# Loading the x2 rows of the last three sets of a graph kernel into the ring of products

## The chip, the cores and the metric

The kernel runs on one core of one Trainium2 chip. The metric is the device time of one execution, in microseconds (us). The time before is the median of three runs. All rows of a trace below come from one profiled execution, with times in us from the first instruction.

## The reference, cut to what matters

A graph of 6250 nodes with 96 features and 106250 edges, sorted by target node, goes through two layers.

```
h     = gelu(x @ W_pre + b_pre)
aggr  = segment_sum(h[src] * edge_attr, dst)
x1    = x + aggr
x2    = layernorm(x + x1 + gelu(gelu(x1 @ W1 + b1) @ W2 + b2))

deg   = max(number of edges into the node, 1)
msgs  = (x2 @ W_lin.T + b_lin)[src] * deg[src]**-0.5 * deg[dst]**-0.5
out   = layernorm(x2 + relu(segment_sum(msgs, dst) + x2 @ W_root.T + b_root))
```

The last line is what the change is about: each node's x2 row is needed twice, once to form the second layer's products and once more at the very end, as the term that is added ahead of the last layernorm.

## The kernel before, in words

**First layer.** The edges are handled in 167 units of 5 tiles of 128 edges (the last unit has one tile of 10 edges). For each unit GpSimd (POOL) issues five indirect DMAs that gather rows of h from a table in HBM into one of 8 places of the tile `gath` (line 917). SyncE (SP) loads the edges' attributes into `edg`. VectorE (DVE) multiplies both into one of 5 places of the ring of products `msg` (line 1364; a place is 5 tiles of 97 words per partition, 96 features and a word that holds 1), and TensorE (PE) sums products by target node through one-hot matrices (line 1577). The last matmul of each group of units raises `s_seg`; when it stands at `GROUPS`, nothing reads `msg` any more.

**Between the layers.** The nodes go in 14 chunks through the dense steps (`step0`, phases 0 to 15). In phase 11 SP stores a chunk's x2 rows from `xr` to the tensor `x2_hbm` in HBM (line 819); the store's landing raises `s_xr` by 16. `xr` has rows of 97 words, as `msg` has.

**Second layer.** The edges of the second layer are handled as blocks of counts: PE multiplies counts by the rows that are to be summed, piece by piece (line 1633), while the gathers of the first layer are still going.

**The end.** The 50 groups of 125 nodes are taken in 11 sets, 0 to 10: nine of 5 groups, then one of 3 and one of 2 (`SETS`). A set goes through `step1`, phases 0 to 7:

- phases 0 to 2, PE: turn the sums so that nodes lie on partitions, and add the last chunks' counts (lines 1694, 1716). The last matmul raises `s_aggn`.
- phase 3, DVE: wait for `s_aggn` and for the set's x2 rows (`s_back`), then lines 1232 (`eps_degs`), 1233 (relu and add, in place in the set's x2 rows) and 1238 (statistics, one per group). For sets 0 to 8 POOL works out mean and variance (`mean_and_var`, lines 929 to 938); for sets 9 and 10 DVE does (lines 1246 to 1253).
- phase 4, ACT: square root of the variance (line 1058). Phase 5, DVE: its reciprocal and the shift (lines 1256, 1258).
- phase 6: scale and shift the rows, in place: ACT all groups but one (line 1063), POOL the last one of sets 0 to 8 (line 945), DVE the last one of sets 9 and 10 (line 1263).
- phase 7, SP: wait for phase 6 and store the set, in two DMAs (line 835).

A program at build time writes one list, `order`, and every engine goes through it in that order and picks its own steps. At the end of the list stands, for c = 0, 1, 2, ...: phases 0 to 3 of set c, then 4 and 5 of set c-1, then 6 and 7 of set c-2. So DVE does phase 3 of set 8 ahead of phase 5 of set 7, and ACT does phase 4 of set 8 ahead of phase 6 of set 7.

**The x2 rows of a set** come back by `load_back(n, c)` on SP (line 809). Their place is `back(c)`: one of the 8 places of `gath`. Sets 0 to 7 are loaded as the last 8 units leave their places. Sets 8, 9 and 10 take the places of sets 0, 1 and 2: `REUSED = 3` has SP issue the load of set 8 right after the store of set 3, that of set 9 after the store of set 4, that of set 10 after the store of set 5, each behind a wait that the store of set 0, 1 or 2 has landed (`s_out`).

Of the kernel before, what the change touches and what calls it, by code (L numbers as in the profile page):

```python
# [13 lines left out]
N_NODES, D = 6250, 96  # L14
# [14 lines left out]
GROUPS = WIDE + UNITS - WIDE * GU  # L29
# [9 lines left out]
GS, ES, MS = 8, 4, 5  # L39
# [22 lines left out]
LATER = 2  # L62

AHEAD = 108
ZS = 5

BY_VECTOR = 2

REUSED = 3


WD = 5
# [8 lines left out]
GD = GW * WD  # L81
# [18 lines left out]
SETS = (0, 5, 10, 15, 20, 25, 30, 35, 40, 45, 48, 50)  # L100
FINALS = len(SETS) - 1

ROWS = (slice(0, GD // 16 * 16), slice(GD // 16 * 16, GD))
# [60 lines left out]
def span_chunk(e):  # L164

    return next(c for c in range(CUTS) if FINE[c + 1] * P >= span_end(e))


def phases_of(c):

    return [p for p in range(PHASES[0]) if c < TWO_FROM or p not in (3, 14, 15)]


def schedule():
# [6 lines left out]
    order, pieces, runs = [], [], []  # L181
# [15 lines left out]
    def upto(e):  # L197

        return min(known, CUTS - 2 if e < EAGER_SPANS else CUTS - 1)
# [18 lines left out]
    def pick(u, least):  # L218
        best, most = None, least - 1
        for e in range(SPANS):  # L220
            ready = span_chunk(e) < known or e >= SPLIT
            if ready and stored[2 * e + 1] + 4 <= u:
                gain = FINE[upto(e)] - FINE[summed[e]]
                if gain > most:
                    best, most = e, gain
        return best
# [5 lines left out]
    def next_piece(u, least):  # L232
        if not open_run:
            e = pick(u, least)
            if e is not None:
                while len(waiting) > 2:
                    order.append(("dense", waiting.pop(0)[1]))
                open_run.extend(begin(e))
        if open_run:
            emit_piece(min(u, UNITS))  # L240
# [51 lines left out]
                    credit = min(credit, 2.0 * CT)  # L292
    order += [("add", g) for g in range(GROUPS) if added[g] == ALL_UNITS]
    order += [("load", c) for c in range(FINALS) if c not in LOADED]
    while open_run or pick(2 * ALL_UNITS, 1) is not None:
        next_piece(2 * ALL_UNITS, 1)
    flush(2 * ALL_UNITS)
# [6 lines left out]
    for p in phases_of(CUTS - 1):  # L304
        order.append(("step0", p, CUTS - 1))
        order.extend(("step1",) + step for step in behind.get(p, ()))
    done = [x[2] for x in order if x[0:2] == ("step1", 1)]
    for c in range(FINALS + 2):
        if c < FINALS:
# [12 lines left out]
def build(nc, x, xT_in, src, dst, first, tile_first, tile_rows, edge, edge_tail, W_pre, b_pre, W1, b1, W2, b2,  # L322
          WlinT, b_lin, WrootT, b_root, out):
    with ExitStack() as ctx:
# [3 lines left out]
        def sem(name):  # L328
            return ctx.enter_context(nc.semaphore(name))
# [6 lines left out]
        x2_hbm = nc.dram_tensor("x2_hbm", (NP, D), F32).ap()  # L336
# [59 lines left out]
        msg = sb("msg", [P, MS, UT, D + 1])  # L396
# [108 lines left out]
        s_seg = sem("s_seg")  # L505
# [31 lines left out]
        s_xr = sem("s_xr")  # L537
        s_shipped = sem("s_shipped")

        s_back = [sem(f"s_back{s}") for s in range(GS)]  # L540
        s_aggn = sem("s_aggn")
        s_f = sem("s_f")
        s_shift = sem("s_shift")
# [2 lines left out]
        s_y_pool = sem("s_y_pool")  # L546
        s_out = [sem(f"s_out{s}") for s in range(ZS)]

# [8 lines left out]
        order, pieces, runs, apart = schedule()  # L557
# [49 lines left out]
        def tiles_in(c, cuts=FINE):  # L607
            return cuts[c + 1] - cuts[c]
# [13 lines left out]
        def out_before(n, c):  # L622

            each = 16 * len(ROWS)
            return each * (n // FINALS * len(range(c % ZS, FINALS, ZS)) + c // ZS)

        def back_count(n, c):

            return 16 * (n // FINALS * len(range(c % GS, FINALS, GS)) + c // GS + 1)

        def x_count(n):

# [17 lines left out]
        def place_of(c):  # L650

            return (ALL_UNITS + c) % GS

        def back(c):

            return gath[0:GD, place_of(c) * UT:place_of(c) * UT + tiles_in(c, SETS)]

        def by_rows(tab, c):

            return tab[set_nodes(c), :].rearrange("(t p) d -> p t d", p=GD)  # L660
# [57 lines left out]
        def _(sp):  # L718
# [81 lines left out]
            def load_back(n, c):  # L800

                sp.wait_ge(s_xr, 16 * (n // FINALS * CUTS + chunks_of(c)))
                if c >= GS:
                    sp.wait_ge(s_out[c - GS], out_before(n, c - GS) + 16 * len(ROWS))
                elif n < FINALS:
                    sp.wait_ge(s_msg, ALL_UNITS - GS + c + 1)
                else:
                    sp.wait_ge(s_ladd[1], ALL_UNITS * WINDOWS + 1)
                sp.dma_start(back(c), by_rows(x2_hbm, c)).then_inc(s_back[c % GS], 16)

            def step_0(p, n, c):
                tiles = tiles_in(c)
# [9 lines left out]
                    sp.dma_start(rows_of(table[1], c), z[:, 1, 0:tiles]).then_inc(s_shipped, 16)  # L822

            def step_1(p, n, c):
                if p == 0 and n >= FINALS and c < GS:
                    load_back(n, c)
                if p == 7:
                    sp.wait_ge(s_y, n + 1)
                    if by_vector(c):
                        sp.wait_ge(s_y_rest, of_its_kind(n, c) + 1)  # L830
                    else:
                        sp.wait_ge(s_y_pool, of_its_kind(n, c) + 1)
                    rows = by_rows(out, c)
                    for part in ROWS:
                        sp.dma_start(rows[part], back(c)[part]).then_inc(s_out[c % ZS], 16)
                    if GS + c - REUSED < FINALS and c >= REUSED:
                        load_back(n + GS - REUSED, c + GS - REUSED)

            stores_sent, loaded, ahead = 0, 0, PS
            for item in order:  # L840
# [23 lines left out]
            with sp.If_ne(flag_reg, 0):  # L864
# [8 lines left out]
                again_0(step_0)  # L873
                for s in range(ZS):
                    sp.wait_ge(s_out[s], out_before(FINALS, s))
                again_1(step_1)
                for s in range(ZS):
                    sp.wait_ge(s_out[s], out_before(2 * FINALS, s))
            for s in range(ZS):
                sp.wait_ge(s_out[s], out_before(FINALS, s))  # L880
# [342 lines left out]
        def node_stage_1(dve, p, n, c):  # L1223
            s, tiles = c + 1, tiles_in(c, SETS)
            rows = back(c)
            if p == 3:
                dve.wait_ge(s_aggn, n + 1)
                dve.wait_ge(s_back[c % GS], back_count(n, c))
                if c < 2:
                    dve.wait_ge(s_parts, n // FINALS * CUTS + CUTS)  # L1230
                turned = turned_set(c)
                dve.tensor_scalar(eps_degs[0:GD, s, 0:tiles], turned[:, :, D], 1.0, EPS * D, ALU.max, ALU.mult)
                dve.scalar_tensor_tensor(out=rows, in0=turned[:, :, 0:D], scalar=0.0,
                                         in1=back(c), op0=ALU.max, op1=ALU.add
                                         ).then_inc(s_f, 1)
                dve.wait_ge(s_f, n + 1)
                for t in range(tiles):
                    last = dve.bn_stats(bns[0:GD, s, t, :], rows[:, t, :])
                last.then_inc(s_stat[1], 1)
            if p == 3 and by_vector(c):  # L1240

                k = of_its_kind(n, c)
                even, dev_even, odd, dev_odd = (bns[0:GD, s, 0:tiles, q] for q in (1, 2, 4, 5))
                m, g, q, v, eps = (t[0:GD, s, 0:tiles] for t in (mean, gap, gap_sq, spread, eps_degs))
                dve.wait_ge(s_stat[1], n + 1)
                dve.tensor_tensor(g, even, odd, ALU.subtract)
                dve.tensor_tensor(v, dev_even, dev_odd, ALU.add).then_inc(s_mean_v, 1)
                dve.tensor_tensor(m, even, odd, ALU.add)
                dve.wait_ge(s_mean_v, k * 3 + 1)
                dve.scalar_tensor_tensor(out=q, in0=g, scalar=D / 4.0, in1=g, op0=ALU.mult, op1=ALU.mult)  # L1250
                dve.tensor_tensor(v, v, eps, ALU.add).then_inc(s_mean_v, 1)
                dve.wait_ge(s_mean_v, k * 3 + 2)
                dve.tensor_tensor(v, v, q, ALU.add).then_inc(s_mean_v, 1)
            if p == 5:
                dve.wait_ge(s_sqrt[1], n + 1)
                dve.reciprocal(inv[0:GD, s, 0:tiles], inv[0:GD, s, 0:tiles]).then_inc(s_inv[1], 1)
                dve.wait_ge(s_inv[1], n + 1)
                dve.scalar_tensor_tensor(out=shift[0:GD, s, 0:tiles], in0=mean[0:GD, s, 0:tiles], scalar=-0.5,
                                         in1=inv[0:GD, s, 0:tiles], op0=ALU.mult, op1=ALU.mult).then_inc(s_shift, 1)
            if p == 6 and by_vector(c):  # L1260
                dve.wait_ge(s_shift, n + 1)
                for t in range((tiles + 1) // 2, tiles):
                    last = dve.tensor_scalar(rows[:, t, :], rows[:, t, :], inv[0:GD, s, t:t + 1],
                                             shift[0:GD, s, t:t + 1], ALU.mult, ALU.add)
                last.then_inc(s_y_rest, 1)
# [548 lines left out]
```

## Time and profile before

| what | value |
|---|---|
| median of 3 runs (lowest, highest) | 1132.56 us (1132.21, 1133.35) |
| profiled execution, its own time | 1137.51 us |
| its span, first to last instruction | 1135.7 us |
| mean granted TensorE clock | 0.899 |
| busy: PE, DVE, ACT, POOL | 83%, 63%, 42%, 74% |
| DMA queues, mean rate | 229 GB/s |

The busy shares are means over stages that differ. For the first 1070 us POOL issues gathers one behind the other; then some 60 us follow in which the last sums, the last chunk and the 11 sets pass through all engines. The change touches only these last 60 us, so the views below are of that stretch. The engine called SPq is SyncE's queue: its rows are the time that it takes to issue a DMA, not the time that the data take.

### The profile page before, as it was taken

The numbers are of one execution on the slowest core, as the hardware profiler recorded it, in microseconds if no ns is written. First come the engines' busy times: TensorE is split into PE (matmuls) and PEld (weight loads), VectorE is DVE, ScalarE is ACT, GpSimd is POOL, SyncE is SP. The second block draws the span as 40 slices with busy tenths as digits, with TensorE's granted clock in tenths as the row PEclk, the third lists the DMA queues.
The fourth block names the chain that finished last, engine by engine and source line by source line (L and its number), as shares of the span: only waits on it lengthen the run. The fifth ranks groups of instructions, "written<-read, shape, count | busy, mean of one in ns | idle before, by whom it ended". The sixth has DMA issues, their size and how long they took to land.

```text
span 1135.7 us, 21042 instructions
## 1 busy us (share of the span) xinstructions
PE 940.9 (83%) x7410; PEld 796.5 (70%) x7847; DVE 720.6 (63%) x1521; ACT 474.0 (42%) x884; POOL 838.1 (74%) x917
## 2 busy tenths in 40 slices
PE   5777677767677977988998889899999989698794
PEld 5754445444454865676777778899999989598794
DVE  8877797677687577656557666434445455456665
ACT  1356686665665566465465556401000010101115
POOL 7877777777777777777777777777777777777704
PEclk9988988788888998786799999999999989689897
DMA  9457777575666878778788899898999879577734
GB/s 290 104 152 247 247 228 252 192 251 178 211 207 197 259 241 285 214 249 258 222 277 280 257 299 305 254 285 260 269 278 279 259 212 273 138 198 194 186 76 106
DMA packets 185722, 260.28 MB, mean 229 GB/s; under 512 B 68650, under 2 KB 163882, under 8 KB 179018
## 3 DMA queue, kind: packets, MB, share of 16 engines
q1 hardware_dynamic: 158328, 215.61, 59.0%
q0 software_dynamic: 26992, 42.82, 15.6%
q8 instruction: 61, 1.00, 0.4%
q10 hardware_dynamic: 290, 0.44, 0.1%
q14 instruction: 51, 0.42, 0.1%
HBM read 173.15 MB, written 85.62 MB: 228 GB/s over the span
## 4 chain that ended last, share of the span: by engine, by line
PE 34%; POOL 28%; issue 12%; ACT 11%; DVE 10%; DMA 4%; DVEq 1%; SPq 0%; ACTq 0%
POOL gath L917 26%; PE bank_q L1633 16%; ACT counts_raw L1020 9%; PE seg_odd L1577 4%; PE bank_q L1609 3%; PE bank_b L1609 3%; PE seg L1577 3%; DMA gath<-table_h,srcs 3%; DVE hots_raw L1462 3%; PE edges_ps L1633 1%; DVE msg L1364 1%; PE bank_a L1537 1%; ACT edges_ps L1074 1%; DVE hots_raw L1460 1%; POOL gath L902 1%
## 5 line engine op out<-in xcount | busy, mean ns | idle before, releaser
L917 POOL DMA_INDIRECT gath<-table_h,srcs x806 | 788.9, 979 | 245.7 <-issue 242.3
L1633 PE MATMUL bank_q<-piece_raw,early_late 128*96 128x250 bf16 x2805 | 337.5, 272 | 7.0 <-DVE sumT L1486 4.6
L1633 PEld LDWEIGHTS bank_q<-piece_raw,early_late 128*96 128x96 bf16 x2805 | 303.7, 124 | 1.9 <-issue 0.5
L1020 ACT CAST counts_raw<-bank_q 128x490 bf16<-128x490 f32 x300 | 185.4, 618 | 201.1 <-PE bank_q L1609 197.9
L1020 ACT CAST counts_raw<-bank_b 128x490 bf16<-128x490 f32 x300 | 186.1, 620 | 47.2 <-PE bank_b L1609 45.5
L1609 PE MATMUL bank_q<-hots_raw 128*128 128x245 bf16 x626 | 135.0, 300 | 81.2 <-ACT counts_raw L1020 56.2
L1462 DVE TENSOR_TENSOR hots_raw<-counters,kb 128x1960 bf16<-128x1960 bf16 (+1 forms) x157 | 182.6, 1163 | 0.0
L1609 PE MATMUL bank_b<-hots_raw 128*128 128x245 bf16 x624 | 134.6, 301 | 20.4 <-ACT counts_raw L1020 7.1
L1577 PE MATMUL seg_odd<-onehot,msg 128*97 128x64 f32 (+1 forms) x832 | 114.0, 294 | 27.0 <-DVE msg L1364 26.6
L1577 PEld LDWEIGHTS seg_odd<-onehot,msg 128*97 128x97 f32 x832 | 105.3, 194 | 35.0 <-DVE msg L1364 32.3
L1577 PE MATMUL seg<-onehot,msg 128*97 128x64 f32 (+1 forms) x830 | 110.8, 290 | 18.9 <-DVE msg L1364 18.6
L1577 PEld LDWEIGHTS seg<-onehot,msg 128*97 128x97 f32 x830 | 103.4, 193 | 28.5 <-DVE msg L1364 26.5
L1460 DVE TENSOR_TENSOR hots_raw<-counters,kb 128x1024 bf16<-128x1024 bf16 (+1 forms) x157 | 106.8, 680 | 24.7 <-PE bank_b L1609 24.6
L1609 PEld LDWEIGHTS bank_q<-hots_raw 128*128 128x128 bf16 x626 | 45.3, 102 | 109.4 <-ACT counts_raw L1020 99.5
L1032 ACT ACTIVATE y<-bank_a,b1c 96x512 f32<-96x512 f32 (+2 forms) x14 | 8.8, 630 | 246.5 <-PE bank_a L1648 246.4
L1364 DVE TENSOR_TENSOR msg<-gath,edg 128x480 f32<-128x480 f32 x112 | 72.9, 651 | 54.4 <-DMA gath<-table_h,srcs 54.3
L1609 PEld LDWEIGHTS bank_b<-hots_raw 128*128 128x128 bf16 x624 | 50.4, 103 | 76.2 <-ACT counts_raw L1020 68.1
L1340 DVE TENSOR_TENSOR onehot<-counters,rel 128x320 f32<-128x320 f32 (+1 forms) x166 | 102.0, 614 | 0.0
L1364 DVE TENSOR_TENSOR msg<-gath,edges_ps 128x480 f32<-128x480 f32 x54 | 35.2, 652 | 78.5 <-ACT edges_ps L1074 77.6
L1486 DVE TENSOR_TENSOR sumT<-sumT,bank_q 96x250 f32<-96x250 f32 x91 | 37.4, 411 | 71.9 <-PE bank_q L1633 64.9
L1525 PEld LDWEIGHTS <-w_pre 97*128 97x128 bf16 x437 | 45.2, 110 | 51.3 <-DVE hots_raw L1462 26.8
L1633 PE MATMUL edges_ps<-piece_raw,early_late 128*96 128x250 bf16 x648 | 80.6, 275 | 0.0
(231 smaller groups left out, 793.2 us busy)
## 6 DMA issues: line engine op xcount, KB each, us to landing
counts_hbm<-counts_raw SPq DMA_DIRECT2D x50, 1531.2 KB
piece_raw<-counts_hbm SPq DMA_DIRECT2D x250, 250.0 KB
edg<-in_edge SPq DMA_DIRECT2D x166, 240.0 KB
gath<-table_h,srcs POOLq DMA_INDIRECT x806
piece_raw<-counts_hbm SPq DMA_DIRECT2D x38, 125.0 KB
piece_raw<-counts_hbm SPq DMA_DIRECT2D x25, 187.5 KB
counts_raw<-counts_hbm SPq DMA_DIRECT2D x4, 625.0 KB, 6.4
table_h<-stage SPq DMA_DIRECT2D x12, 192.0 KB, 4.9
```

Source lines behind the costliest of these rows:

```text
L902: pool.indirect_dma_start(gath[:, t, :], None, x, bass.IndirectOffsetOnAxis(ap=srcs[:, t:t + 1], axis=0)).then_inc(s_xrows[t // CT], 16)
L917: pool.indirect_dma_start(gath[0:k, u % GS * UT + j, :], None, table[0], bass.IndirectOffsetOnAxis(ap=srcs[0:k, t:t + 1], axis=0)).then_in ...
L1020: act.copy(counts[:, k % 2, :, i * WD:(i + 2) * WD].rearrange("p a (w n) -> p a w n", w=2), counted).then_inc(s_kept, 1)
L1340: dve.tensor_tensor(onehot[:, s, :, 0:w], iota_ps[:, 0:w].unsqueeze(1).to_broadcast([P, UT, w]), rel[:, u * UT:(u + 1) * UT].unsqueeze(2). ...
L1364: dve.tensor_tensor(msg[:, s, :, 0:D], gath[:, slot_tiles(u), :], edges, ALU.mult).then_inc(s_msg, 1)
L1460: dve.tensor_tensor(hot_b(j)[:, 0:n], iota_b.unsqueeze(1).to_broadcast([P, n, P, 2]), blocks.unsqueeze(2).to_broadcast([P, n, P, 2]), ALU. ...
L1462: dve.tensor_tensor(hot_k(j)[:, 0:n], iota_k.unsqueeze(1).to_broadcast([P, n, KC, 2]), keys.unsqueeze(2).to_broadcast([P, n, KC, 2]), ALU. ...
L1486: dve.tensor_tensor(total, total, run_sum, ALU.add).then_inc(s_dense, 1)
L1525: pe.ldweights(w_pre[:].bitcast(BF16)[:, 0:P])
L1577: last = pe.matmul(group_sum(g), msg[0:k, u % MS, j, :], onehot[0:k, u % MS, j, 0:reach(g)], start=(u == first_unit(g) and j == 0), stop=( ...
L1609: last = pe.matmul(pair_bank(m)[:, w * KC:(w + 1) * KC], hot_b(j)[:, i, :, w], hot_k(j)[:, i, :, w], start=True, stop=True)
L1633: mm = pe.matmul(sums(r)[0:D, 0:DN], parts[:, FINE[c] + i, part, :], rows, start=(first and i == 0 and part == 0), stop=(last and i == til ...
```

## The change

Sets 8, 9 and 10 no longer wait for places of `gath`. Their x2 rows are loaded into places 0, 1 and 2 of `msg`, in the first 96 of 97 words, behind a wait that all segment sums have been taken (`s_seg` at `GROUPS`). The load of set 8 stands in the list after the loads of the last counts; those of sets 9 and 10 stand after the last chunk's steps, the last of them behind the wait for the last chunk's x2 rows. SP no longer issues loads between stores. Each set has a semaphore for its load; the stores' landings are counted by two semaphores instead of five. All other instructions of the sets keep their order and their engine; for sets 8 to 10 they work in `msg`.

```diff
-ZS = 5
+ZS = 2
+LAST_BACKS = 2
-REUSED = 3
...
     order += [("load", c) for c in range(FINALS) if c not in LOADED]
+    order += [("back", c) for c in range(GS, FINALS - LAST_BACKS)]
     while open_run or pick(2 * ALL_UNITS, 1) is not None:
         next_piece(2 * ALL_UNITS, 1)
...
         order.extend(("step1",) + step for step in behind.get(p, ()))
+    order += [("back", c) for c in range(FINALS - LAST_BACKS, FINALS)]
...
-        s_back = [sem(f"s_back{s}") for s in range(GS)]
+        s_back = [sem(f"s_back{c}") for c in range(FINALS)]
...
         def back(c):
+            if c >= GS:
+                return msg[0:GD, c - GS, 0:tiles_in(c, SETS), 0:D]
             return gath[0:GD, place_of(c) * UT:place_of(c) * UT + tiles_in(c, SETS)]
...
             def load_back(n, c):
                 sp.wait_ge(s_xr, 16 * (n // FINALS * CUTS + chunks_of(c)))
-                if c >= GS:
-                    sp.wait_ge(s_out[c - GS], out_before(n, c - GS) + 16 * len(ROWS))
+                if c >= GS and n < FINALS:
+                    sp.wait_ge(s_seg, GROUPS)
...
-                sp.dma_start(back(c), by_rows(x2_hbm, c)).then_inc(s_back[c % GS], 16)
+                sp.dma_start(back(c), by_rows(x2_hbm, c)).then_inc(s_back[c], 16)
...
                     for part in ROWS:
                         sp.dma_start(rows[part], back(c)[part]).then_inc(s_out[c % ZS], 16)
-                    if GS + c - REUSED < FINALS and c >= REUSED:
-                        load_back(n + GS - REUSED, c + GS - REUSED)
...
-                dve.wait_ge(s_back[c % GS], back_count(n, c))
+                dve.wait_ge(s_back[c], back_count(n))
```

## Rows read from the trace of the kernel before

**Rows 1.** Page, part 4: the whole chain's shares of the span by line.

```profile
POOL gath L917 26%; PE bank_q L1633 16%; ACT counts_raw L1020 9%; PE seg_odd L1577 4%; PE bank_q L1609 3%; PE bank_b L1609 3%; PE seg L1577 3%; DMA gath<-table_h,srcs 3%; DVE hots_raw L1462 3%; PE edges_ps L1633 1%; DVE msg L1364 1%; PE bank_a L1537 1%; ACT edges_ps L1074 1%; DVE hots_raw L1460 1%; POOL gath L902 1%
```

**Rows 2.** Chain of waits, from 1108 us: start, length, what.

```profile
1119.44 5.03 DMA gath<-x_hbm
```

**Rows 3.** Timeline of DVE, from 1110 us: start, length, instruction, count [idle before <-releaser].

```profile
1116.11 0.17 DVE L1232 TENSOR_SCALAR eps_degs<-bank_q 125x5 f32<-125x5 f32 x1
...
1117.98 0.17 DVE L1258 SCALAR_TENSOR_TENSOR shift<-mean,inv 125x5 f32<-125x5 f32 x1
1122.31 0.16 DVE L1232 TENSOR_SCALAR eps_degs<-bank_q 125x5 f32<-125x5 f32 x1 [4.17 <-DMA gath<-x_hbm]
...
1124.91 0.16 DVE L1232 TENSOR_SCALAR eps_degs<-edges_ps 125x3 f32<-125x3 f32 x1 [0.64 <-DMA gath<-x_hbm]
...
1127.10 0.16 DVE L1232 TENSOR_SCALAR eps_degs<-seg 125x2 f32<-125x2 f32 x1
...
1128.84 0.16 DVE L1258 SCALAR_TENSOR_TENSOR shift<-mean,inv 125x3 f32<-125x3 f32 x1
```

**Rows 4.** Timeline of SP, three windows from 1108 us.

```profile
1117.02 0.26 SPq L809 DMA_DIRECT2D gath<-x_hbm  x1
...
1119.44 1.09 SPq L809 DMA_DIRECT2D gath<-x_hbm  x1
...
1128.82 0.83 SPq L835 DMA_DIRECT2D out_y<-gath  x2
...
1129.88 1.83 SPq L835 DMA_DIRECT2D out_y<-gath  x4
```

**Rows 5.** Timeline of PE: the counts of set 8.

```profile
1116.48 1.50 PE L1716 MATMUL bank_q<-early_late,edg 128*128 128x96 bf16 x30
```

**Rows 6.** Timeline of POOL, from 1115.9 us.

```profile
1117.86 0.20 POOL L929 TENSOR_TENSOR gap<-bns 125x5 f32<-125x5 f32 x1
...
1119.38 0.42 POOL L945 TENSOR_SCALAR gath<-gath,inv,shift 125x96 f32<-125x96 f32 x1
1124.06 0.20 POOL L929 TENSOR_TENSOR gap<-bns 125x5 f32<-125x5 f32 x1 [4.25 <-DVE bns L1238]
```

**Rows 7.** Timeline of ACT, from 1104 us.

```profile
1119.54 1.52 ACT L1063 ACTIVATE gath<-gath,shift,inv 125x96 f32<-125x96 f32 x4
1125.62 0.21 ACT L1058 ACTIVATE inv<-spread 125x5 f32<-125x5 f32 x1 [4.56 <-POOL spread L938]
...
1127.27 1.53 ACT L1063 ACTIVATE gath<-gath,shift,inv 125x96 f32<-125x96 f32 x4
1128.75 0.21 ACT L1058 ACTIVATE inv<-spread 125x2 f32<-125x2 f32 x1
1129.04 1.18 ACT L1063 ACTIVATE gath<-gath,shift,inv 125x96 f32<-125x96 f32 x3
```

**Rows 8.** Timeline of all engines, from 1085 us.

```profile
1088.90 2.72 SPq L796 DMA_DIRECT2D edg<-counts_hbm  x3
...
1089.52 0.38 PE L1577 MATMUL seg_odd<-onehot,msg 10*97 10x64 f32 x2
...
1097.61 0.36 SPq L819 DMA_DIRECT2D x_hbm<-xr  x1
```

**Rows 9.** Timeline of SP, from 1040 us: its last issues of pieces.

```profile
1080.44 3.58 SPq L780 DMA_DIRECT2D piece_raw<-counts_hbm  x4
```

**Rows 10.** DMA issues of the whole span: size, median us to landing.

```profile
table_h<-stage SPq DMA_DIRECT2D x12, 192.0 KB, 4.9
```

**Rows 11.** Table of windows: length, busy (count) of five engines, PE clock, DMA share, GB/s.

```profile
1098.40:1099.10 0.70, 0.55 (x5) 0.55 (x6) 0.00 (x0) 0.10 (x1) 0.00 (x0) 1.00 0.51 141
...
1127.00:1128.00 1.00, 0.00 (x0) 0.00 (x0) 0.93 (x5) 1.00 (x5) 0.43 (x1) 0.50 0.89 229
```

**Rows 12.** Page, part 5: VectorE writing `msg` (busy, mean ns, idle before).

```profile
L1364 DVE TENSOR_TENSOR msg<-gath,edg 128x480 f32<-128x480 f32 x112 | 72.9, 651 | 54.4 <-DMA gath<-table_h,srcs 54.3
```

**Rows 13.** Groups by line, 1100 to 1132 us: VectorE writing `gath`.

```profile
L1233 DVE SCALAR_TENSOR_TENSOR gath<-bank_q,gath 125x480 f32<-125x480 f32 x4 | 2.6, 648 | 0.0
```

More of the change, by code:

```diff
@@ L625, in out_before, with back_count @@
             return each * (n // FINALS * len(range(c % ZS, FINALS, ZS)) + c // ZS)
-        def back_count(n, c):
-            return 16 * (n // FINALS * len(range(c % GS, FINALS, GS)) + c // GS + 1)
+        def back_count(n):
+            return 16 * (n // FINALS + 1)
         def x_count(n):
@@ L824, in step_1 @@
             def step_1(p, n, c):
-                if p == 0 and n >= FINALS and c < GS:
+                if p == 0 and n >= FINALS:
                     load_back(n, c)
```

## The prediction

> **What bounds the kernel now.** I read the page's chain first, because it says which engine's work ends last: POOL's gathers hold 26% of the span, PE's sums come next [rows 1]. None of that is touched, so whatever the change does must be found behind the gathers, in the last 60 us. There I read the chain piece by piece, from 1108 us. It runs along POOL's short operations on the sets, and then the largest piece of the whole end comes: 5.03 us of `DMA gath<-x_hbm` from 1119.44, the load of set 9's x2 rows; the work ends with ACT's last tile at 1129.04 + 1.18 = 1130.22 [rows 2, 7]. Then the engines' timelines. DVE begins set 7 at 1116.11 and finishes the shift of set 6 at 1117.98 + 0.17; its next row is set 8 at 1122.31, with 4.17 us idle that a DMA ended, and set 9 at 1124.91 has 0.64 us of the same kind [rows 3]. PE had the sums of set 8 ready at 1116.48 + 1.50 = 1117.98 [rows 5]. The wait is for the load alone: SP issued it at 1117.02, 5.2 us ahead of its use, because it had to come behind the store of set 3 [rows 4]. DVE's stall spreads: POOL waits 4.25 us for the statistics of set 8 [rows 6], ACT 4.56 us for POOL [rows 7]. PE has nothing left to do by then. So at this place a transfer of 5 us stands bare, and the end is as late as that makes it.
>
> **The change part by part.**
>
> *The loads of sets 8 to 10 leave the tail.* Three issues (0.26, 1.09 and one like them) go from between the stores [rows 4]. I take the new times in order, each as a distance that a row of before shows.
>
> DVE, set 8: it needs PE's sums (1117.98) and DVE itself, whose shift of set 6 ends at 1118.15 [rows 3, 5]. I take the middle, 1118.06, since POOL (next) can't use an earlier one. Before it was 1122.31, so 4.25 us earlier.
>
> POOL, mean and variance of set 8: POOL started set 7 at 1117.86, 1.75 us behind DVE's start of set 7 [rows 3, 6]; for set 8 that gives 1118.06 + 1.75 = 1119.81. POOL is free from 1119.38 + 0.42 = 1119.80 [rows 6], so this fits to the hundredth, and there is no more to be had at this point: 1119.81 against 1124.06 is 4.25.
>
> ACT, root of set 8: 1125.62 came 1.56 behind POOL's start at 1124.06, so 1121.37. ACT has finished set 6 at 1119.54 + 1.52 = 1121.06 and is free [rows 6, 7].
>
> From there ACT is what is late next. Its rows go without a gap from the root of set 8 (1125.62) to that of set 10 (1128.75), 3.13 us, and the last tile of set 8 ended at 1127.27 + 1.53 = 1128.80 [rows 7]. Moved by 4.25 these are 1124.50 and 1124.55. DVE must keep ahead: a whole round of 5 groups (set 7 to set 8) is 1118.06 - 1116.11 = 1.95, so set 9 starts at 1120.01; set 9 to set 10 took 2.19 and set 10 to the shift of set 9 1.74 [rows 3], so set 10 starts at 1122.20 and the shift of set 9 at 1123.94. Before, ACT waited for that shift (1128.84 + 0.16, then 1129.04); now it is 0.4 us early and ACT goes on at 1124.60, a gain of another 0.19.
>
> SP, stores: set 8's two DMAs followed ACT's end by 0.02 and took 0.83 [rows 4, 7]: 1124.57 to 1125.40. Sets 9 and 10 took 1.83 together. They start when ACT's two tiles of set 9 are done (1129.88 against ACT's start at 1129.04 is 0.84, so 1125.44) or when SP has got through its waits (0.1 us behind 1125.40); I take 1125.52. The last issue ends at 1127.35, before at 1129.88 + 1.83 = 1131.71 [rows 4]. Behind it lie landing and exit, 1135.7 - 1131.71 = 4.0 us, the same in both; three waits fewer there lie beside the landing and are put at nothing. The sum is 1131.71 - 1127.35 = 4.36, and I say **4.3 us**. The two idle times of DVE, 4.17 + 0.64 = 4.81 [rows 3], are its upper end as far as the wait goes.
>
> *The loads' new places.* The load of set 8 stands behind the three loads of counts, which leave SP at 1088.90 + 2.72 = 1091.62; the new wait for all sums is over by then, as PE's last sums end at 1089.52 + 0.38 = 1089.90, and by the cuts it needs x2 rows of chunks 0 to 11 of 0 to 13 only [rows 8]. What is queued behind it on SP is the store of the last chunk's x2 rows at 1097.61, 6 us later [rows 8]; the last issue of a piece of counts, which PE could have missed, is from 1080.44 [rows 9]. The load of set 9 comes at 1098. That of set 10 waits for the store of 1097.61 to land. The trace of before shows no wait for such a landing. Its nearest row is the table's stores, 4.9 us for a tile twice as large [rows 10], and the packets of the store itself lie before 1099.10 [rows 11], 1.5 us behind its issue. So it is between 1.5 and 4.9 us; I take 4, issue at 1102, data by 1107, 15 us ahead of use at 1122.20. Behind this wait stand the stores, the first at 1110: cover of 8 us. So all of this costs nothing, unless one of these waits grows by far more than what it stands for.
>
> *Working in `msg`.* Sets 8 to 10 now have rows 97 words apart instead of 96. VectorE writing `msg` took 651 ns for 128x480 words, and 648 for the same columns in `gath` [rows 12, 13]: 0.003 us an instruction, nothing. For the stores the nearest row is the x2 store out of `xr`, which has the same 97-word rows: in its window 141 GB/s at a share of 0.51, 17.3 GB/s for each busy engine of the 16; the stores out of `gath` in 1127 to 1128 had 229 at 0.89, 16.1 [rows 11]. So it costs nothing; the ends are 0 and, were a store a tenth slower, 0.04 us for the last set's 94 KB at 229 GB/s.
>
> Here a rule speaks against the change. The Trainium skill (DMA: Bandwidth & Descriptors, How a descriptor splits into AXI transactions) has it that a transaction starts from a 256-byte boundary, so that a run which starts elsewhere pays for bytes that it doesn't want. By its beats of 32 bytes a 384-byte run takes 12 to 20, and with a 388-byte pitch nearly all runs start off the boundary; as an estimate from that page the last store would be up to a half slower, 0.2 us, and the sum 4.1. The row of `xr` does not show it, so I leave it out of the sum.
>
> **Against the clock.** The profiled execution's own time is 1137.51 for a span of 1135.7; the median of the runs is 1132.56, 4.95 lower. I take the gain to be the same there: 1132.56 - 4.3 = **1128.3 us**. Before's three runs lie within 1.1 us, and I call 0.2%, 2.3 us, the least that can be told from no change.
>
> **The rivals.**
>
> *A smaller gain: SP's issues get long in the new tail.* One load's issue took 1.09 instead of 0.26 [rows 4]. SP is nearly full from 1124.57 on, so one such issue there goes straight into the end: 0.8 us, two 1.7, time 1129.1 to 1130.0. For it: with stores alone SP has issues as long as the work. Against it: the last six before took 0.44 each, with none among them [rows 4].
>
> *No change that can be told: another wait takes the place.* The rest of ACT, POOL or DVE would have to lose 2 us of the 4.3. ACT has 7 tiles of sets 8 to 10, so 0.29 us a tile over the 0.38 of now (1.53 / 4 [rows 7]). Or the stores fall behind: sets 4 to 10 are 30 groups of 125 rows of 384 bytes, 1.4 MB, 6.3 us at 229 GB/s [rows 11], and from 1118 on have over 9 us. Both speak against it. Time 1131.5.
>
> *Slower: SP stands before the load of set 10.* Its wait for the last chunk's x2 rows is new ahead of all stores. Eleven stores at 1.83 / 2 = 0.92 us take 10.1 [rows 4]; from a landing past 1110 the first ones are late, past 1117.2 the last one is, and past 1131.71 - 10.1 = 1121.6 the end is later than before. Each us from there costs one: a landing 26 us behind the issue (1123.6) gives 1132.56 + 2.0 = 1134.6. For it: no row shows how long this landing takes. Against it: it would be five times the 4.9 us of the table's stores [rows 10].
>
> **How the numbers follow.** Forecast 75%, its own range 1127.4 to 1129.0 (0.6 us of repeatability and 0.25 for the distances). A smaller gain, 13%; no change, 8%; slower, 4%. The range reaches down to 1126.9, the full 4.81 and a low run, and up to 1130.2, two long issues. Faster is the first two, 0.88.
>
> **What would show it.** Right: no idle time with a DMA as its end on DVE in the last 30 us; set 8 on DVE 1.9 to 2.0 us behind set 7; POOL without a pause from set 7 to set 8; ACT near full from there to the end; SP's loads of sets 8 to 10 ahead of the first store, and the last issue 4.2 to 4.5 us nearer to the start of set 7. Wrong: DVE's phase 3 of sets 8 to 10 longer than before, a store issue over 1 us in the last five sets, or SP's first store held up behind the tiles of set 0; the prediction falls if the time is above 1130.3.

## The result and the profile after

| what | before | after |
|---|---|---|
| median of 22 runs each, us (lowest, highest) | 1134.14 (1130.55, 1138.82) | 1130.57 (1127.60, 1135.18) |
| profiled execution, own time | 1137.51 | 1129.68 |
| its span | 1135.7 | 1127.8 |
| mean granted TensorE clock | 0.899 | 0.904 |

The ratio is 0.9971, with a 95% interval of [0.9959, 0.9982]: faster by 3.3 us, between 2.0 and 4.6 (1134.14 times 1 less the ratio). The forecast was 1128.3 us and the range ended at 1130.2; the measured 1130.57 lies above it. A gain of 4.3 is inside the measured interval. The level that it was subtracted from was too low.

The two profiled executions differ by 7.9 us in span, more than the change gives. So in what follows times are counted from the moment at which DVE begins set 7 (its `eps_degs` row): 1116.11 before [rows 3], 1112.61 after. What lies behind it I call the tail: 1135.7 - 1116.11 = 19.6 us before, 1127.8 - 1112.61 = 15.2 after, 4.4 less. The other 3.5 us lie ahead of set 7.

Timeline of DVE, after (start, length, instruction [idle before <-releaser]), the rows that answer to [rows 3]:

```profile
1112.61 0.17 DVE L1233 TENSOR_SCALAR eps_degs<-bank_q 125x5 f32<-125x5 f32 x1
...
1114.55 0.16 DVE L1233 TENSOR_SCALAR eps_degs<-bank_q 125x5 f32<-125x5 f32 x1
1114.63 0.65 DVE L1234 SCALAR_TENSOR_TENSOR msg<-bank_q,msg 125x480 f32<-125x480 f32 x1
...
1116.81 0.16 DVE L1233 TENSOR_SCALAR eps_degs<-edges_ps 125x3 f32<-125x3 f32 x1 [0.27 <-issue]
...
1119.07 0.16 DVE L1233 TENSOR_SCALAR eps_degs<-seg 125x2 f32<-125x2 f32 x1
...
1120.81 0.16 DVE L1259 SCALAR_TENSOR_TENSOR shift<-mean,inv 125x3 f32<-125x3 f32 x1
```

The idle 4.17 and 0.64 us that a DMA ended are gone. Set 8 starts 1.94 us behind set 7, where it took 6.20.

Timelines of POOL and ACT, after, against [rows 6, 7]:

```profile
1116.29 0.20 POOL L930 TENSOR_TENSOR gap<-bns 125x5 f32<-125x5 f32 x1
...
1119.25 0.42 POOL L946 TENSOR_SCALAR msg<-msg,inv,shift 125x96 f32<-125x96 f32 x1 [0.60 <-DVE shift L1259]
```

```profile
1117.85 0.21 ACT L1059 ACTIVATE inv<-spread 125x5 f32<-125x5 f32 x1 [0.30 <-POOL spread L939]
...
1119.49 1.53 ACT L1064 ACTIVATE msg<-msg,shift,inv 125x96 f32<-125x96 f32 x4
1120.93 0.19 ACT L1059 ACTIVATE inv<-spread 125x2 f32<-125x2 f32 x1
1121.02 1.17 ACT L1064 ACTIVATE msg<-msg,shift,inv 125x96 f32<-125x96 f32 x3
```

POOL's 4.25 us of waiting for set 8 are gone and ACT's 4.56 are 0.30; ACT goes from there to 1122.19 without a gap.

Timeline of SP's queue, after, against [rows 4] (five windows; one row can hold several issues):

```profile
1088.38 0.66 SPq L812 DMA_DIRECT2D msg<-x_hbm  x1
1094.12 0.36 SPq L822 DMA_DIRECT2D x_hbm<-xr  x1
1094.58 1.55 SPq L812 DMA_DIRECT2D msg<-x_hbm  x2
1106.75 14.09 SPq L838 DMA_DIRECT2D out_y<-gath  x16
...
1121.05 3.84 SPq L838 DMA_DIRECT2D out_y<-msg  x6
...
1121.98 2.03 SPq L838 DMA_DIRECT2D out_y<-msg  x2
```

The three loads are out at 1096.13, ahead of the first store, so the new waits cost nothing. The stores of sets 8 to 10 took 3.84 us from the first issue to the end of the last; the two of set 9 alone took 2.03.

The chain of waits stops at ACT's last tile, 5.6 us before the end of the span. What ends the execution is read from the rows of the kernel's last line (engine, instruction: length in ns, start of the first and the last in us). First before, then after:

```profile
L324 POOLq DRAIN  x1: 7238/7238/7238, 1128.2 to 1128.2; - x1
...
L324 SPq DRAIN  x1: 7/7/7, 1133.4 to 1133.4; - x1
```

```profile
L325 POOLq EVENT_SEMAPHORE  x2: 17/17/17, 1127.6 to 1127.7; - x2
L325 POOLq DRAIN  x1: 7172/7172/7172, 1120.4 to 1120.4; - x1
...
L325 SPq DRAIN  x1: 7/7/7, 1126.9 to 1126.9; - x1
```

In both kernels POOL's drain, 7.2 us long, ends last: 1128.2 + 7.24 = 1135.4 before, 1120.4 + 7.17 = 1127.6 after. SP, with all stores landed, is there 2.0 and 0.7 us earlier. (Each engine has one such drain in the rows of the last line, behind all its work; a store has landed when SP's wait for it is over.)

### The profile page after: what moved, and what is told of

Its sections match the earlier page's. It is cut to its first block, busy times and chain, and to the rows that moved or that the text cites. A ratio compares the mean times of both kernels' runs of the same rounds, so it can differ in the third digit from the quotient of the medians.

```text
span 1127.8 us, 21041 instructions
## 1 busy us (share of the span) xinstructions
PE 936.2 (83%) x7410; PEld 790.0 (70%) x7847; DVE 720.8 (64%) x1521; ACT 473.5 (42%) x884; POOL 833.3 (74%) x917
## 4 chain that ended last, share of the span: by engine, by line
PE 39%; POOL 24%; issue 11%; ACT 10%; DVE 10%; DMA 4%; DVEq 1%; ACTq 0%
POOL gath L918 22%; PE bank_q L1634 20%; ACT counts_raw L1021 8%; PE seg_odd L1578 4%; PE seg L1578 3%; PE edges_ps L1634 3%; PE bank_q L1610 3%; DVE hots_raw L1463 3%; PE bank_b L1610 3%; DMA gath<-table_h,srcs 3%; DVE hots_raw L1461 1%; DVE msg L1365 1%; PE bank_a L1538 1%; ACT edges_ps L1075 1%; POOL gath L903 1%
## 5 line engine op out<-in xcount | busy, mean ns | idle before, releaser
L1578 PE MATMUL seg_odd<-onehot,msg 128*97 128x64 f32 (+1 forms) x832 | 109.5, 286 | 24.3 <-DVE msg L1365 23.8
L1578 PEld LDWEIGHTS seg<-onehot,msg 128*97 128x97 f32 x830 | 100.9, 189 | 33.7 <-DVE msg L1365 31.9
L1578 PEld LDWEIGHTS seg_odd<-onehot,msg 128*97 128x97 f32 x832 | 101.8, 189 | 31.4 <-DVE msg L1365 28.7
```

What stands on the lines that cost most here:

```text
L1578: last = pe.matmul(group_sum(g), msg[0:k, u % MS, j, :], onehot[0:k, u % MS, j, 0:reach(g)], start=(u == first_unit(g) and j == 0), stop=( ...
```

## The experiments

The theories: **A**, the gain is the wait for the loads, because they come early. **B**, it is the other place, `msg`. **C**, POOL's drain sets the end. **D**, the last store plus 4.0 us sets it, as the prediction had it. **E**, fetches of program text lengthen SP's issues. Tails are counted from the start of set 7 as above; ratios are to the kernel before, with their 95% interval.

**Loads late, places new.** Sets 8 to 10 work in `msg`; their loads are issued where they were before.

```diff
+REUSED = 3
+LATE = (8, 9, 10)
...
-    order += [("back", c) for c in range(GS, FINALS - LAST_BACKS)]
...
-    order += [("back", c) for c in range(FINALS - LAST_BACKS, FINALS)]
...
+                    nxt = GS + c - REUSED
+                    if REUSED <= c and nxt in LATE and n < FINALS:
+                        load_back(nxt, nxt)
```

> The x2 rows of sets 8 to 10 go to the ring of products as in the changed kernel, but their loads are issued where the kernel before issued them, behind the stores of sets 3, 4 and 5. Tail means from DVE's start of set 7 to the end of the span: 19.6 us before, 15.2 after the change. Theory A (the gain is the bare wait for the loads): DVE idles 4.2 us before set 8 and some 0.6 before set 9 again, the tail is 19.3 to 19.9, the ratio to before 0.999 to 1.001. Theory B (the gain comes from the new place, the semaphores or the shorter list, not from the time of issue): no idle time at set 8, tail 15.2, ratio 0.997.

Ratio 1.0006 [0.9986, 1.0026], tail 1134.0 - 1114.44 = 19.5. DVE's timeline:

```profile
1114.44 0.16 DVE L1236 TENSOR_SCALAR eps_degs<-bank_q 125x5 f32<-125x5 f32 x1
...
1120.40 0.16 DVE L1236 TENSOR_SCALAR eps_degs<-bank_q 125x5 f32<-125x5 f32 x1 [3.93 <-DMA msg<-x_hbm]
...
1123.33 0.16 DVE L1236 TENSOR_SCALAR eps_degs<-edges_ps 125x3 f32<-125x3 f32 x1 [0.96 <-DMA msg<-x_hbm]
```

Both waits are back, and the whole gain is gone. B falls: the places alone are worth nothing.

**Set 8 alone early, sets 9 and 10 alone early.** The late ones keep their places in `gath`, their old turn on SP and their old wait for a store's landing (for which the edit also gives back the semaphores).

```diff
+LATE = (9, 10)        # the other kernel: (8,)
...
-            if c >= GS:
+            if c >= GS and c not in LATE:
                 return msg[0:GD, c - GS, 0:tiles_in(c, SETS), 0:D]
...
+                    nxt = GS + c - REUSED
+                    if REUSED <= c and nxt in LATE:
+                        load_back(n + GS - REUSED, nxt)
```

> Only set 8 is loaded early into the ring of products; sets 9 and 10 go to the places of sets 1 and 2 as before, behind the stores of sets 4 and 5. Theory A: set 8 starts at once, then DVE stands before set 9, whose load is issued 3.3 us behind the start of set 7 and takes 4 to 5 us, so the end of POOL's and ACT's work is 1.5 to 2.5 us earlier than before and not 4.2: tail 17.2 to 18.2, ratio 0.998 to 0.9985. If the idle times simply added up (4.17 for set 8, 0.64 for set 9), the tail would be 15.8.

> Only sets 9 and 10 are loaded early into the ring of products; set 8 goes to the place of set 0 as before, behind the store of set 3. Theory A: DVE idles 4.2 us before set 8 as before, set 9 follows without a wait, 0.7 us earlier than before: tail 18.7 to 19.1, ratio 0.9992 to 0.9996, not to be told from 1. Theory B would give the same ratio as the whole change, 0.997.

With set 8 early: 0.9978 [0.9965, 0.9991], tail 18.4, a little over what was expected. With sets 9 and 10 early: 0.9985 [0.9970, 1.0001], tail 1135.0 - 1116.04 = 18.9. DVE's timelines, in this order:

```profile
1113.83 0.17 DVE L1247 TENSOR_SCALAR eps_degs<-bank_q 125x5 f32<-125x5 f32 x1
...
1119.70 0.16 DVE L1247 TENSOR_SCALAR eps_degs<-edges_ps 125x3 f32<-125x3 f32 x1 [3.88 <-DMA gath<-x_hbm]
```

```profile
1121.70 0.16 DVE L1247 TENSOR_SCALAR eps_degs<-bank_q 125x5 f32<-125x5 f32 x1 [3.62 <-DMA gath<-x_hbm]
...
1123.92 0.16 DVE L1247 TENSOR_SCALAR eps_degs<-edges_ps 125x3 f32<-125x3 f32 x1 [0.25 <-issue]
```

Alone the parts are worth 1.2 and 0.7 us of tail, together 4.4. The stall of before is one stall with two causes in a row: with set 8's load away, set 9's (issued only at 1114.71) holds DVE 3.88 us. DVE does that set ahead of the shift of set 8, so POOL still waits 4.05 us for its last tile.

**The drain, asked directly.** Ahead of its end POOL waits until ACT has scaled the last set; nothing else is changed.

```diff
             final_by_pool(0)
+            pool.wait_ge(s_y, FINALS)
```

> The changed kernel, and POOL waits for ACT's last tile before it goes to its end. In both traces POOL's last step is a drain of 7.2 us, and the span ends when it is over. Theory C (the end of the span is POOL's end of work plus that drain): POOL's drain starts some 3 us later, the tail is 18.0 to 18.6, the ratio to before 0.9985 to 0.9997. Theory D (as predicted: the end is the last store's issue plus 4.0 us of landing and exit): POOL has 3 us to spare, the tail stays at 15.2 and the ratio at 0.997.

Tail 1136.7 - 1118.62 = 18.1, ratio 0.9977 [0.9960, 0.9995]. The rows of the last line:

```profile
L325 POOLq DRAIN  x1: 7160/7160/7160, 1129.3 to 1129.3; - x1
...
L325 SPq DRAIN  x1: 7/7/7, 1132.3 to 1132.3; - x1
```

The drain starts at 10.7 instead of 7.8 and the tail is longer by the same 2.9, while SP is done 4.4 us before the end. So in the trace C holds and D falls: where POOL goes to its end is where the end is set. The ratio alone could not tell them: it lies under the range expected of C, and its interval takes in both.

**The kernel after, a second time.** No edit.

> The changed kernel once more, on the chip of the three kernels below. Its tail (DVE's start of set 7 to the end of the span) was 15.20 us; the other profiles of one kernel's tail agree within 0.1. Expected 15.1 to 15.3 again, while the start of set 7 may lie anywhere between 1111 and 1119 us, as in the profiles so far; the ratio to before 0.996 to 0.998.

0.9964 [0.9942, 0.9986], tail 15.3. Here SP comes last, 0.1 us behind POOL's drain (1125.9 + 7.16 = 1133.1):

```profile
L325 POOLq DRAIN  x1: 7162/7162/7162, 1125.9 to 1125.9; - x1
...
L325 SPq DRAIN  x1: 7/7/7, 1133.2 to 1133.2; - x1
```

So after the change the two are nearly level, and C holds of the kernel after only within some tenths of a us.

**POOL's last set given to DVE.** Set 8's mean, variance and last tile go from POOL to DVE too.

```diff
-BY_VECTOR = 2
+BY_VECTOR = 3
```

> The changed kernel with BY_VECTOR = 3: DVE instead of POOL works out mean and variance of set 8 and scales its last groups (ACT three of five, DVE two). POOL's last work becomes set 7's tile, some 2 us earlier. Theory C (POOL's end plus its drain of 7.2 us ends the span): POOL's way ends at 13.2 to 13.6 us behind the start of set 7, so the last store's landing ends the span now: its last issue ends at 11.3 to 12.4, and the tail is 13.8 to 14.8. Theory D (the end is the last store's issue plus 4.0 us): 15.3 to 16.4, no gain, since DVE has more to do.

Tail 14.1, ratio 0.9969 [0.9953, 0.9984]. The drain is over at 1125.3 + 7.16 = 1132.5, and now SP comes last:

```profile
L325 POOLq DRAIN  x1: 7161/7161/7161, 1125.3 to 1125.3; - x1
...
L325 SPq DRAIN  x1: 7/7/7, 1133.2 to 1133.2; - x1
```

With POOL's drain out of the way SP, which waits for its last store to land, sets the end, 1.1 us earlier than in the kernel after. The ratio cannot tell the two kernels apart.

**The last set's stores issued by ACT**, on top of the edit before.

```diff
+BY_ACT = (10,)
...
+                if p == 7 and c in BY_ACT:
+                    act.wait_ge(s_y, n + 1)
+                    act.wait_ge(s_y_rest, of_its_kind(n, c) + 1)
+                    for part in ROWS:
+                        act.dma_start(by_rows(out, c)[part], back(c)[part]).then_inc(s_out[c % ZS], 16)
```

> As by_vector_3, and the two stores of set 10 are issued by ACT behind its last tile instead of by SP. With POOL's drain out of the way SP's queue is what is left: set 10's stores no longer stand behind set 9's. Theory C: tail 13.3 to 13.9, ratio to before 0.9945 to 0.9955, the best of these kernels. Theory D: not under 14.3.

A miss: tail 14.7, 0.9972 [0.9956, 0.9987]. The last store was out at 11.19, but SP reached its own end only 2.9 us later, at 1126.8, and ACT at 1127.1:

```profile
L326 POOLq DRAIN  x1: 7160/7160/7160, 1118.7 to 1118.7; - x1
...
L326 SPq DRAIN  x1: 7/7/7, 1126.8 to 1126.8; - x1
...
L326 ACTq DRAIN  x1: 80/80/80, 1127.1 to 1127.1; - x1
```

**PE kept from its end.** In the kernel after, two 16 KB fetches on queue q8 fall into the tail while PE, which is done, goes on to the end of its program. Here PE waits first.

```diff
+            pe.wait_ge(s_y, FINALS)
             flag_reg = left_flag(pe)
```

> The changed kernel, and PE waits for ACT's last tile before it goes to its end. In both traces SP's issues of over 1 us in the tail lie on fetches of 16 KB of program (queue q8), the last two of which follow PE's end by 1.3 and 4.6 us. Theory E (such a fetch holds up a store's issue while it runs): the two fetches move behind 9.6 us from the start of set 7, no store of sets 6 to 9 takes over 0.6 us to issue, and one of set 10 may. Theory F (the long issues come from the stores' own data in the queue): 1.19 and 1.15 us at sets 6 and 9 stay. The tail is 15.2 by theory C as long as PE's own end is not later than POOL's; up to 16.5 if it is.

One profile, span 1127.1, tail 15.4. The rows of queue q8 (packets, MB, share of 16 engines) of after in 1121.6 to 1122.9, and of this kernel in 1122.9 to 1124.6 (from 1117.3 to 1122.9 it has none), then its SP:

```profile
q8 instruction: 1, 0.02, 5.1%
```

```profile
q8 instruction: 1, 0.02, 5.7%
```

```profile
1117.41 0.84 SPq L838 DMA_DIRECT2D out_y<-gath  x2
...
1120.15 3.14 SPq L838 DMA_DIRECT2D out_y<-msg  x6
...
1121.17 0.83 SPq L838 DMA_DIRECT2D out_y<-msg  x2
```

The fetch has moved with PE, and set 9's two issues take 0.83 us instead of 2.03, set 6's pair 0.84 instead of 1.57. E holds for these stores, in one profile. It is not the whole of it: before, the load of 1119.44 took 1.09 us to issue with no packet of q8 from 1119.3 to 1120.6, so the expectation's "in both traces" is not right and something else can lengthen an issue too. The last store is out 0.7 us earlier (11.60), which the tail doesn't feel, since POOL's drain starts at 7.9 and ends it.

**Both edits**: DVE does set 8, and PE waits.

> BY_VECTOR = 3 and PE's end behind ACT's last tile together, to have both the early end of POOL and no fetch of 16 KB on the stores of sets 6 to 9. By theories C and E POOL's way ends at 13.3 us behind the start of set 7, the last store's issue ends at 11.4 to 11.8 (12.06 with the fetches), and the tail is 13.4 to 13.8, the shortest so far (14.05 with BY_VECTOR = 3 alone). If only the landing of the last store counts it is 13.3 to 13.5; if an engine's own end after its branch counts, PE's may make it 14 to 15. The ratio to before should be 0.9945 to 0.9955, with an uncertainty of about 0.0015.

A miss: tail 1131.3 - 1115.15 = 16.1, though the ratio is 0.9959 [0.9937, 0.9980]. POOL is done at 1121.1 + 7.21 = 1128.3; PE, held back, and SP end last, both at 1131.0:

```profile
L1750 PEldq COMPARE_BRANCH  x1: 4724/4724/4724, 1126.2 to 1126.2; - x1
```

```profile
L325 POOLq DRAIN  x1: 7210/7210/7210, 1121.1 to 1121.1; - x1
...
L325 PEldq DRAIN  x1: 68/68/68, 1131.0 to 1131.0; - x1
L325 SPq DRAIN  x1: 7/7/7, 1131.0 to 1131.0; - x1
```

PE's branch over a part of the program that isn't run took 4.72 us (4.17, 4.09 and 4.01 in the three profiles of the kernel after). SP, whose last issue was out at 12.03, waited 2.4 us for the last store to land, where it waited 0.7 in the kernel after. So this run does not tell which of the two set the end; the expectation had the landing too short and PE's end too early.

**Three repeats**, without an edit: the kernels before, after, and with DVE doing set 8.

> The kernel before once more, to see what repeats. Its tail was 19.61 us: expected 19.4 to 19.8 again, with 3.9 to 4.3 us of idle time on DVE before set 8. The start of set 7 may lie anywhere from 1111 to 1119 us and should be later the lower the clock granted to TensorE is between the last gather and set 7.

> The changed kernel a third time, on one chip with BY_VECTOR = 3, for the two to be compared. Tail 15.1 to 15.4 us. The sum of what is shown so far gives the change 4.3 to 4.4 us in the tail, 0.9961 to 0.9962 of before; two measurements gave 0.9971 and 0.9964. Expected 0.995 to 0.998.

> BY_VECTOR = 3 again. Its tail was 14.05 us, 1.2 less than the change's, but its ratio (0.9969) was not lower. If the tail carries over to the time the ratio is 0.0010 under that of the changed kernel beside it, about the uncertainty of one such comparison; if it does not, something earlier in the kernel pays for it. Expected tail 13.9 to 14.3, ratio 0.994 to 0.997.

Before: tail 1134.1 - 1114.52 = 19.6, with 4.18 us of DVE's wait for the load and a drain of 7.20. The start of set 7 did not follow the clock as expected: it came 1.6 us earlier than in the first profile though the clock granted from the last gather on was lower (0.92 against 0.97), because that gather had ended 5.7 us earlier. After: tail 15.2, 0.9965 [0.9948, 0.9981]. DVE doing set 8: 0.9944 [0.9927, 0.9962], tail 15.4, a miss: SP had issues of 1.77 and 1.18 us at sets 6 and 8, and its last store was out at 12.81. So one kernel's tail can differ by 1.4 us between two profiles. Its median was below that of the kernel after on both occasions (1130.25 against 1131.28, 1128.82 against 1130.45), but the intervals overlap: a better version is likely and not shown.

## Why the prediction came out as it did

**The wait for the loads: right, to hundredths.** Counted from the start of set 7, predicted and measured: DVE's set 8 at 1.95 and 1.94, POOL's at 3.70 and 3.68, ACT's root at 5.26 and 5.24, ACT's set 10 at 8.49 and 8.41, SP's store of set 8 at 8.46 and 8.44. With the loads late all of it is gone.

**What is late next: right up to ACT.** DVE came to set 9 at 4.20 instead of 3.90 and to set 10 at 6.46 instead of 6.09, late by 0.3 of "issue" at set 9, and ACT didn't feel it. The new waits on SP were covered as said: the last load was out 10 us ahead of the first store. Set 10's load was out 2.0 us behind the start of the store that it waits for (1094.12 to 1096.13), where the sum took 4; the rival with SP standing there, which needed 26, does not occur.

**SP's stores: the size was off.** "Sets 9 and 10 took 1.83 together" carried over as it was; in the new tail the last issue was out at 12.28 and not at 11.24. So SP's last issue came 3.3 us nearer to the start of set 7 (15.60 to 12.28), not the 4.2 to 4.5 that the prediction named as a sign of being right. The two issues of set 9 are the 1 us, and the experiment that holds PE back removes it. So the rival of long issues did come true, and with it a sign of being wrong, issues of 1.19 and 1.15 us at sets 6 and 9: fetches of program text fall between the last stores. It cost nothing of the tail, for the next reason.

**"Behind it lie landing and exit, 4.0 us, the same in both": this term was wrong.** It took the last store as the end, and the 4.0 as fixed. They were 15.2 - 12.28 = 2.9 after. What ends the profiled execution of both kernels is POOL's drain, 7.2 us long behind POOL's work. Its start came 4.3 earlier (12.1 to 7.8), as POOL's set 8 did (4.25 predicted). So it was luck that the sum of 4.36 met the 4.4 of the tail: it was added up for SP's last issue, which moved by 3.3 only, with an exit that shrank by 1.1. POOL, which did end the program, moved by about as much as the sum. The lines were there to be read: the drain's rows stand under the last line of the kernel, and I took from the span only how far its end lay behind the last store.

**The failed step is "Against the clock".** "1132.56 - 4.3", from three runs that "lie within 1.1 us", with "0.6 us of repeatability", set the level and, with two long issues, the range's upper end. A sign against it was on record: the profiled execution of before took 1137.51, 4.2 above the highest of the three. Before had 1134.14 over the 22 runs beside after, and 1137.66, 1134.10, 1134.46 and 1134.04 in the four later groups of 17 to 35 runs; single runs spread from 1130.5 to 1145.1. With 1134.14 the same gain gives 1129.8, inside the range. The remaining 0.7 us lie inside the interval of the gain. The three ratios of the kernel after, 0.9971, 0.9964 and 0.9965, are gains of 3.3, 4.1 and 4.0 us; the tail's 4.4 is inside each interval.

Where the spread sits can be seen in part, its cause not. Two profiles of the same kernel, after, in the stretch from POOL's last gather to set 7 (length, then PE, PEld, DVE, ACT, POOL busy, PE clock, DMA share, GB/s):

```profile
1075.22:1112.61 37.39, 35.56 (x538) 34.61 (x585) 25.53 (x107) 10.09 (x30) 9.43 (x48) 0.97 0.36 90
```

```profile
1075.44:1117.42 41.98, 40.15 (x541) 39.12 (x588) 25.53 (x107) 10.08 (x30) 9.44 (x48) 0.86 0.32 80
```

PE has about 540 matmuls in both and is busy nearly throughout; the granted clock was 0.97 of the 2.4 GHz level in one and 0.86 in the other, and the stretch is 4.6 us longer. DVE, ACT and POOL have the same busy time. Over all profiles the stretch took 36.9 to 42.0 us, and the long ones belong to no one edit. What lets the clock fall in one execution and not in the next stays open.

The rest of the spread lies ahead of that stretch: POOL's last gather ended between 1073.5 and 1079.2 us in the 14 profiles. The 3.5 us ahead of set 7 by which the profiled executions of before and after differ are of this kind. Before, the same stretch:

```profile
1079.19:1116.11 36.92, 35.09 (x535) 34.15 (x581) 25.53 (x106) 10.07 (x30) 9.48 (x48) 0.97 0.31 78
```

It starts 4.0 us later than in after and is 0.5 shorter. Why the gathers end so far apart was not tried.

**The store rows, 97 words apart: about a tenth for set 8, not nothing.** The store of set 8 out of `msg` is read in the kernel with PE held, where no fetch of 16 KB lies beside it. In 1121 to 1122 us it moved 204 GB/s at a share of 0.88, 14.5 for each busy engine of the 16, where stores out of `gath` had 16.1 [rows 11]:

```profile
1121.00:1122.00 1.00, 0.00 (x0) 0.00 (x0) 0.10 (x1) 0.30 (x1) 0.00 (x0) 0.50 0.88 204
```

Other kernels say the same of set 8: out of `msg` 14.5 where DVE does set 8 (1129.6 to 1130.6) and 14.7 with the loads late (1128.0 to 1129.1); out of `gath` 16.0 before (1128.3 to 1129.2) and 15.9 with sets 9 and 10 alone early (1127.7 to 1128.6). That is the "tenth slower" that the prediction had as its far end, and the row of `xr`, 17.3 at a share of 0.51, did not foretell it. It cost nothing of the tail: the kernel with late loads stores out of `msg` too and has the tail of before, 19.5 against 19.6.

The Trainium skill (DMA: Bandwidth & Descriptors, How a descriptor splits into AXI transactions) would have an engine lose part of its rate to rows that start off a 256-byte boundary. The traces agree in the direction, but with a tenth and not the half that the prediction estimated from the page as the most; that the boundary is the reason no run shows.

## What to carry to other kernels

Look at what ends each engine's program, drains and branches too, before a fixed exit is put behind the last store: here the engine that ended last had no work in the last 7 us. Where a stall has two causes in a row, half the cure gives far less than half the gain. And take the level of a time, and how far it repeats, from many runs: three that agree within 1.1 us lay 1.6 below the median of 22.

## What the runs showed of the hardware

- POOL's drain at the end of the program took 7.16 to 7.24 us in all 14 profiles, whenever its work ended. What it does in that time no run tells.
- A 16 KB fetch of program text on q8 beside stores goes with long issues on SP: 1.19 and 1.15 us in the kernel after, up to 1.77 elsewhere, where others take 0.3 to 0.5. The fetches followed PE when it was made to wait. An issue of 1.09 us before had no such fetch beside it.
- The store of set 8 ran at 14.5 to 14.7 GB/s for each busy DMA engine out of rows 97 words apart (three kernels), and at 15.9 and 16.0 out of rows 96 words apart (two).
- PE's branch over an unused part of the program took 3.65 and 3.91 us in two profiles of before, 4.17, 4.09 and 4.01 in three of after, and 4.72 in the kernel where both DVE and PE were changed. What sets it wasn't tried.
